# Order of the work between the QKV projections and head 0 of the attention

### Which function is being tuned?

```python
h = layernorm(x) * (1 + ca) + sa
q, k, v = split(h @ Wqkv.T + bqkv, 3)              # 16 heads of 32 channels
q, k = rope(q), rope(k)                            # x * cos + rotated(x) * sin
att = softmax(where(causal, q @ k.T / sqrt(32), -inf))
y = (att @ v) @ Wo.T + bo
x = x + ga * y
...                                                # then the experts
```

### Which lines change?

Piece 15's sum, high and split are issued after head 0's rounds 2 and 3 of scores (`closing[3]`) rather than at the end of the projections. The memset that writes the row of ones of QK's second half ("second") moves to after rounds 8 and 9 (`closing[9]`) and gets one more wait, for the sums of head 0 up to round 9. On SyncE, the twelve DMAs that load head 1's q and k go ahead of the store of piece 15, behind a wait for the last V projection, and the DMA that puts head 0's second half of maxima into QK goes ahead of the waits for the stores to DRAM.

```diff
--- before.py
+++ after.py
@@ -147,13 +147,14 @@
             out += [("sum", n - 1), ("high", n - 1), ("split", n - 1)]
         out += [("proj", n, 1), ("shuffle", n), ("mul", n, 0), ("mul", n, 1)] + maxima[1:2]
         out += [("vproj", j, g)] + maxima[2:] + [step for step in spread[n] if step[0] != "max"]
-    return out + [("sum", NCK - 1), ("high", NCK - 1), ("split", NCK - 1), ("second",)]
+    return out
 
 
 FIRST_HALF = sum(qb < NT // 2 for qb, _, _ in TILES)
 LAST_CHUNK = sum(qb < NT - TPC for qb, _, _ in TILES) + 8
 TILES_FROM = 2
 FIRST_TILES_FROM = 4
+SECOND_AT = 9
 OUT_AT = (10, 10, 11, 12, 13, 14, 15, 16)
 
 
@@ -196,6 +197,8 @@
         if i == TPC - 1:
             closing[last + t].append(("moments",))
     closing[last + NR].append(("normed",))
+    closing[3] = [("sum", NCK - 1), ("high", NCK - 1), ("split", NCK - 1)] + closing[3]
+    closing[SECOND_AT].append(("second",))
     closing[NR * (H - 3)].append(("fold",))
     closing[last - 1].append(("widen", 0))
     closing[last + 5].append(("widen", 1))
@@ -766,6 +769,12 @@
                     wait_apart(sp, y_used, TPC * (ci + 1))
                     sp.dma_start(out[bass.ds(ci * CH, CH), :].rearrange("(t p) c -> p t c", p=P), x1[:, j % 2]).then_inc(x1_out[j % 2], 16)
 
+                def load_stack(hh):
+
+                    g, h = divmod(hh, GH)
+                    for j in range(NCH):
+                        stack(hh, j, qkd[b, g, h * HD:(h + 1) * HD, :, j * CH:(j + 1) * CH])
+
                 for n in range(NCK):
                     j, g = divmod(n, NG)
                     if g == 1 and j + 2 < NCH:
@@ -779,8 +788,13 @@
                         max_row(0, 0)
                     if g == 0 and j > 0:
                         store_values(j - 1)
+                    if n == NCK - 1:
+
+                        wait_apart(sp, valued, N_V * (b + 1))
+                        load_stack(1)
                     store_parts(n)
                 store_values(NCH - 1)
+                max_row(0, 1)
                 for i in range(2):
 
                     wait_apart(sp, st_out[i], 16 * (NCK // 2) * (b + 1))
@@ -790,10 +804,10 @@
                     if hh >= 2:
 
                         wait_apart(sp, s2_ready, NPT_B * b + NTILE * (hh - 1))
-                    if hh < H:
-                        for j in range(NCH):
-                            stack(hh, j, qkd[b, g, h * HD:(h + 1) * HD, :, j * CH:(j + 1) * CH])
-                    max_row(hh - 1, 1)
+                    if 2 <= hh < H:
+                        load_stack(hh)
+                    if hh >= 2:
+                        max_row(hh - 1, 1)
                     if hh >= 2:
                         move(hh - 2, NCH - 1)
                     move(hh - 1, 0)
@@ -962,6 +976,7 @@
                             wait_apart(pool, st_out[i], 16 * (NCK // 2) * (b + 1))
                         wait_apart(pool, valued, N_V * (b + 1))
                         wait_apart(pool, rope_mul, 2 * NCK * (b + 1))
+                        wait_apart(pool, sum_done, N_SUM * H * b + SUMS[SECOND_AT])
                         nc.gpsimd.memset(QK[3 * HD:3 * HD + 1, 1, 1, :].bitcast(F32), 1.0).then_inc(ones_set, 1)
                         wait_apart(pool, ones_set, 3 * b + 3)
                     elif kind == "mul":
```

### Where does the old version spend its time?

How to read it: one execution, slowest core, us unless ns; L and a number is a source line. 1 busy time by engine, 2 the same in 40 slices (tenths; PEclk the granted TensorE clock), 3 DMA queues, 4 the chain that set the end, 5 groups by cost and what they waited for, 6 DMA issues and landing times. The chain is left out here.

```text
span 4268.8 us, 81098 instructions
## 1 busy us (share of the span) xinstructions
PE 3857.2 (90%) x21344; PEld 2337.8 (55%) x21344; DVE 2754.6 (65%) x5889; ACT 1806.6 (42%) x3526; POOL 2780.5 (65%) x2251
## 2 busy tenths in 40 slices
PE   5989999987999999879899999879899999859998
PEld 2754544456744454457554544457545444547776
DVE  3767677466757767476667776567676774645655
ACT  1345555423355555332355555233455555211111
POOL 3768788824668878716678888427687888215554
PEclk8989999998999999989899999889899999979999
DMA  6543333242533333334433333425333332349997
GB/s 210 180 119 91 91 99 108 79 181 98 178 93 100 86 102 96 120 135 148 139 91 100 99 98 108 155 82 179 115 90 91 99 105 81 102 135 258 258 257 190
DMA packets 305135, 549.12 MB, mean 129 GB/s; under 512 B 59572, under 2 KB 99636, under 8 KB 301492
## 3 DMA queue, kind: packets, MB, share of 16 engines
q1 hardware_dynamic: 283192, 485.62, 37.8%
q0 software_dynamic: 21504, 58.40, 5.8%
HBM read 311.86 MB, written 174.85 MB: 114 GB/s over the span
## 5 line engine op out<-in xcount | busy, mean ns | idle before, releaser
L1141 ACT ACTIVATE Pt<-PS 128x512 f32<-128x512 f32 (+3 forms) x2560 | 1205.9, 542 | 1004.6 <-PE PS L1334 554.9
L1006 POOL TENSOR_TENSOR Sm<-Pt 128x512 f32<-128x512 f32 (+3 forms) x960 | 1029.5, 1078 | 389.6 <-ACT Pt L1141 383.6
L1653 DVE TENSOR_REDUCE part<-PS 128x1 f32<-128x512 f32 x1536 | 1003.5, 685 | 334.6 <-PE PS L1311 329.6
L1311 PE MATMUL PS<-QK 96*128 96x512 f32 (+3 forms) x2560 | 1026.8, 419 | 88.6 <-DVE mT L1668 24.4
L1334 PE MATMUL PS<-QK 97*128 97x512 f32 (+3 forms) x2560 | 991.8, 409 | 38.7 <-DMA QK<-mT 18.5
L1358 PE MATMUL PS<-Pt,V 128*32 128x512 f32 (+3 forms) x5120 | 870.0, 554 | 42.5 <-POOL Sm L1006 42.3
L1362 PE MATMUL PS<-Sm,onesv 128*32 128x512 f32 (+3 forms) x1920 | 818.8, 535 | 0.0
L1649 DVE CUSTOM_DVE_ANT_0 PS<-PS,consts 128x128 f32<-128x128 f32 (+3 forms) x1024 | 503.8, 495 | 415.8 <-PE PS L1311 408.5
L1334 PEld LDWEIGHTS PS<-QK 97*128 97x128 f32 x2560 | 488.0, 193 | 474.7 <-issue 345.7
L1006 POOL TENSOR_TENSOR Sm<-Sm,Pt 128x512 f32<-128x512 f32 (+1 forms) x640 | 713.2, 1114 | 50.2
L1311 PEld LDWEIGHTS PS<-QK 96*128 96x128 f32 x2560 | 496.0, 195 | 299.5 <-DVE part L1653 110.8
(11 more groups left out here) (169 smaller groups left out, 4962.6 us busy)
## 6 DMA issues: line engine op xcount, KB each, us to landing
QK<-qkd SPq DMA_DIRECT2D x720, 128.0 KB, 3.1
qkd<-st SPq DMA_DIRECT2D x64, 1024.0 KB, 4.5
Wg<-wgu SPq DMA_DIRECT2D x48, 768.0 KB
o<-od SPq DMA_DIRECT2D x448, 64.0 KB, 2.0
W<-wd SPq DMA_DIRECT2D x3, 6144.0 KB, 21.5
Wd<-wdn SPq DMA_DIRECT2D x48, 384.0 KB
xin<-x SPq DMA_DIRECT2D x16, 1024.0 KB, 7.9
vd<-vst SPq DMA_DIRECT2D x16, 1024.0 KB, 6.1
```

What stands on the lines that cost most here:

```text
L1006: nc.gpsimd.tensor_tensor(total, of[0][:, first:CH] if i == 1 else total, of[i][:, first:CH], ALU.add).then_inc(sum_done, 1)
L1141: nc.scalar.activation(Pt[:, t % NPT, first:CH], S2[t % NS2][:, first:CH], ACT.Exp, scale=SCALE).then_inc(exp_done, 1)
L1311: mm(s1[:, 0:w], QK[0:3 * HD, hh % 2, 0, qb * P:(qb + 1) * P], QK[0:3 * HD, hh % 2, 1, c * CH:c * CH + w], start=True, stop=True).then_inc ...
L1653: v.reduce_max(part[:, qb, cc:cc + 1], s1[:, 0:w], AX.X).then_inc(s1_dve, 1)
```

### What were the times without the change?

| what | value |
|---|---|
| time, median of 3 runs | 4267.28 us (4266.71 to 4272.08) |
| profiled execution, span | 4268.8 us |
| PE / DVE / POOL / ACT busy, share of the span | 90% / 65% / 65% / 42% |
| the engines in 205 to 236 us (projections of batch 0): PE busy, granted clock | 30.51 of 31.00 us, 1.00 |
| 236 to 249 us (the step to head 0) | 8.34 of 13.00 us, 0.61 |
| 249 to 262 us (head 0, rounds 2 to 5) | 6.28 of 13.00 us, 0.50 |
| 262 to 290 us | 27.38 of 28.00 us, 0.92 |
| 290 to 350 us (attention) | 58.59 of 60.00 us, 1.00 |

### Did it help?

The kernel needs nearly the same time, 0.48% less.

The changed kernel takes 4246.01 us (median of 4 runs, 4242.23 to 4248.53), the kernel before 4266.99 us in the same comparison (4262.75 to 4272.08). The ratio is 0.9952, 95% interval 0.9939 to 0.9965: faster by 21 us, a little over half of the 36 us that were forecast. The profiled execution has a span of 4246.7 us.

What follows compares the result with a forecast made beforehand. In the step to attention, chains on other engines bound TensorE, the maxima's DMA last; all that follows is bound by TensorE. Round 5 9.3 us earlier per batch, 37 us in four batches, gives 4231 us, between 4218 and 4246.

Steps and rivals of the forecast that it cites:

- 37 us of gain counted from the rows: Round 5 of head 0 starts near 251.8 instead of 261.1: 9.3 us per batch, 37 us in four batches.
- TensorE's waits in the step are ended by chains on other engines: Step to attention, batch 0: TensorE waits 3.0 us for exponentials, 1.8 for sums behind the memset, 4.5 for the maxima's DMA.
- The eight last maxima end near 243.2: VectorE, head 0: the last maxima with gathering and negation begin near 237.4, not 242.0, and end near 243.2, not 247.8.
- The twelve loads of head 1's q and k are out of the way by 244.2: Stack loads, 7.8 us in all, run from 236.4 to 244.2 instead of starting at 250.33.
- The last piece's sum, high and split run until 246.8: After the maxima, sum, high and split end about 246.8; three stores of about 2 us precede the maxima's DMA, issued near 249.
- That DMA lands 2.8 us after its issue, as before: The DMA of head 0's second half of maxima, issued near 249, lands near 251.8, where round 5 starts.
- TensorE's work ahead of round 5 fits just into the 15 us up to there: TensorE's work before round 5, 14.6 us less what a higher clock gives back, just fits into 15 us.
- the strongest way to the other side: Deferred sum, high and memset delay heads 0 and 1: TensorE loses some 11 us per batch, near 4275 us; slower chance 0.02.

### Why was the prediction half right?

Forecast was 4231 us (4218 to 4246), 37 us of gain counted from the rows; measured were 4246.0 us, a gain of 21 us. The direction was right; the landing time of one small DMA was wrong. The main cause of the gain is the earlier start of head 0's round 5, the first round that needs the second half of head 0's row maxima in QK. The DMA that brings these maxima left at 250.65 us instead of 258.33, since it no longer stands behind the waits for the stores and behind head 1's loads; the new order of DMAs alone gained 18.7 us. Round 5 starts 20.1 us after the head's first score instead of 24.6 us (mean of the four batches), 17.8 us in all. The main cause of the shortfall is that the small DMA of these maxima is issued right behind 2.25 MB of stores and lands only when they have drained: with this DMA alone moved ahead of the stores, the kernel took 4197.7 us.

| kernel | first score to round 5, us | round 5 to round 7, us | change of both against before, us | measured against before, us |
|---|---|---|---|---|
| before | 98.2 | 25.3 | | |
| the change | 80.3 | 24.1 | -19.1 | -21.0 |
| its DMA order alone | 84.3 | 20.9 | -18.3 | -18.7 |
| its places on the engines alone | 121.8 | 23.5 | +21.9 | +18.5 |
| the change, maxima after one store | 66.6 | 24.0 | -32.9 | -36.8 |
| the change, maxima ahead of the stores | 44.8 | 18.4 | -60.3 | -65.2 |

(Head 0's first score, its round 5 and its round 7, by the starts of TensorE's matmuls in each trace, summed over the four batches. The last column is a difference of medians, each against the kernel before in the same comparison.)

The steps of the prediction, with the times of batch 0 where no other is named:

- TensorE's waits in the step are ended by chains on other engines, and the DMA of the maxima is the last of them: right. Before, TensorE waited 18.5 us for it in the four batches (4.5 in batch 0), and after the change 34.6 us (7.1 in batch 0); it stayed the last gate.
- The eight last maxima end near 243.2: right, they are negated at 242.6 to 242.9. The twelve loads of head 1's q and k are out of the way by 244.2: right, they end at 243.6.
- The last piece's sum, high and split run until 246.8, stores of about 2 us follow, and the DMA of the maxima is issued near 249: 1.65 us too early. The split ended at 247.59 (it took 1.92 us instead of 1.22), and from the first store to the DMA it was 2.8 us (247.82 to 250.65).
- That DMA lands 2.8 us after its issue, as before: this is the step that failed. Before, it was issued after waits for the stores, and nothing but the 128 KB loads stood ahead of it. Now it is issued right behind the stores, and round 5 starts 5.6 us after the issue. With one store of 1 MB ahead it was 4.2 us. The late issue and the slow landing together are 4.4 us in batch 0, which is the difference between the forecast start of 251.8 and the measured 256.24. Over the four batches round 5 was to come 37 us earlier and came 17.8 us earlier.
- TensorE's work ahead of round 5 fits just into the 15 us up to there: too cautious. In the changed kernel TensorE was there at 249.2, and with the maxima ahead of the stores at 248.4.
- The deferred work and the memset cost more than they bring (the strongest way to the other side): the whole change did not end above the kernel before. But the two halves of the change depend on each other. The deferred sum, high, split and memset alone made the kernel slower (4281.4 us), and the DMA order alone was worth as much as the whole change (4244.2 us). What the engines' part frees is worth having only once the maxima no longer stand behind the stores: then the whole stands at 4197.7 us. With the DMA order alone TensorE waits for no DMA at round 5 but comes there late itself, at 258.2, held by ScalarE and GpSimd; so to send the maxima still earlier should bring nothing there, which was not run.
- Left out of the sum was the clock behind round 5. After its wait TensorE works at half clock (granted clock 0.50, 1.2 GHz) until about 262 in batch 0; a group of three products with V takes 1.07 us there and 0.63 us at full clock. This hardly touched the change itself, since round 5 to round 7 was at half clock before it too (25.3 us in four batches before, 24.1 after). It counts once the wait goes: with the maxima ahead of the stores the four waits of 34.6 us shrank to 0.5, and round 5 to round 7 took 18.4 us. The Trainium skill, "TensorE: Matmul & The Clock Gate", section "What's actually happening", calls the half rate the default that activity lifts; the traces agree, with 0.50 at the end of each of the four waits for the maxima (7.1 to 10.1 us) and 1.00 again only after further rounds.

The Trainium skill, "DMA: Bandwidth & Descriptors", section "Queues, rings and completion order", says that the DMAs of one issuing engine lie in one ring per DMA engine, taken in the order of issue, and that a semaphore's increment lands only after all earlier writes of that DMA engine. The traces agree: 2.8, 4.2 and 5.6 us from issue to round 5 with 0, 1 and 2.25 MB of stores just ahead.

Of the gain beyond the earlier round 5, 21.0 - 17.8 = 3.2 us, 1.2 us lie between round 5 and round 7. The rest was not traced to a cause: the time from round 5 to the next batch's first score differs between the two traces by -2.2, +4.5 and +1.5 us in batches 0 to 2, and the time from the last round 5 to the end by -7.7 us, so that much is not settled by one trace.

### What carries over to other kernels?

A small DMA that TensorE waits for must be priced with the bytes that were issued just ahead of it on the same queue, not with the landing time that it shows behind an empty one. If its data are ready earlier than those of the stores, it goes first: here they were ready at 242.9 and left at 250.65. And when two halves of a reordering feed one gate, time them apart too, since one half may lose by itself and the other may already bring all that is gained.

### What did the runs show that was not expected?

A wait of TensorE cost more than its length: with the maxima's DMA ahead of the stores its waits for this DMA fell by 34.1 us in the four batches, and the time fell by 44 us. Of the difference, 5.6 us are the faster way from round 5 to round 7. One batch was no measure of the wait. It was 7.1 and 7.3 us in batches 0 and 3, where the clock was mostly at half ahead of it, and 10.1 us in batches 1 and 2, where it was full, while round 5 came 20.0 to 20.2 us after the first score in all four: ahead of a gate that lands late, a faster TensorE gained nothing. Nor did the clock behave alike in all batches of one kernel: with the DMA order alone round 5 to round 7 took 3.98 us in two batches and 6.5 us in the other two, at 0.50. The deferred split took 1.92 us where the same instruction took 1.22 us before; it overlaps there with GpSimd's sums, but no run separates the two.
